# A decoder layer: the third norm's inverse deviation is moved from the normalisation into the row scales

**Trace summary.** The page is one execution under the profiler, slowest core; times in us unless marked ns, Lnnn a source line. Parts: engine busy times, 40 slices in busy tenths (PEclk is TensorE's granted clock), DMA queues, the critical chain, the costliest instruction groups (busy, mean ns, idle before and its releaser), DMA issues. The chain is left out here.

```text
span 560.8 us, 9511 instructions
## 1 busy us (share of the span) xinstructions
PE 533.3 (95%) x2716; PEld 432.1 (77%) x2716; DVE 435.7 (78%) x1124; ACT 256.7 (46%) x616; POOL 380.9 (68%) x489
## 2 busy tenths in 40 slices
PE   4799999999999999999999989999999999999963
PEld 3688888888878888888887668888888888888841
DVE  5877777776777587777766578999999998999881
ACT  5221222222245122222221344777777777777793
POOL 1566666666366456666565445599999999999677
PEclk9999999999999999999999989999999999999995
DMA  6610101106001001101110011222222222222112
GB/s 233 222 39 19 39 19 39 39 19 229 19 20 37 20 24 34 39 19 39 23 36 0 0 39 41 55 77 77 75 77 77 77 76 77 77 75 77 59 55 94
DMA packets 19597, 33.50 MB, mean 60 GB/s; under 512 B 3513, under 2 KB 3897, under 8 KB 19547
## 3 DMA queue, kind: packets, MB, share of 16 engines
q1 hardware_dynamic: 19547, 32.91, 18.3%
HBM read 24.51 MB, written 8.39 MB: 59 GB/s over the span
## 5 line engine op out<-in xcount | busy, mean ns | idle before, releaser
L988 PE MATMUL bank<-wkh,R 128*128 128x512 f32 x384 | 132.5, 407 | 2.4 <-DVE R L644 1.4
L988 PE MATMUL bank<-wqh,R 128*128 128x512 f32 x384 | 132.7, 407 | 0.0
L988 PE MATMUL bank<-R 128*128 128x512 f32 (+1 forms) x480 | 122.1, 395 | 2.8 <-DVE R L644 2.8
L988 PEld LDWEIGHTS bank<-R 128*128 128x128 f32 (+1 forms) x480 | 89.8, 188 | 24.2 <-DVE R L644 3.4
L309 POOL TENSOR_TENSOR F<-F 128x256 f32<-128x256 f32 x64 | 58.7, 917 | 51.7 <-DVE F L669 51.5
L988 PEld LDWEIGHTS bank<-wkh,R 128*128 128x128 f32 x384 | 73.8, 192 | 20.0 <-DVE R L644 1.8
L988 PEld LDWEIGHTS bank<-wqh,R 128*128 128x128 f32 x384 | 72.4, 189 | 15.2
L668 DVE TENSOR_TENSOR F<-bank,rope_s 128x512 f32<-128x512 f32 x64 | 44.1, 688 | 51.4 <-PE bank L988 51.4
L300 POOL TENSOR_TENSOR st<-st,consts 128x1 f32<-128x1 f32 x96 | 18.6, 194 | 87.3 <-DVE st L660 87.2
L988 PE MATMUL bank<-wkl,R 128*128 128x512 f32 x192 | 77.1, 402 | 0.0
L988 PE MATMUL bank<-wql,R 128*128 128x512 f32 x192 | 75.6, 394 | 0.0
(11 more groups left out here) (107 smaller groups left out, 999.9 us busy)
## 6 DMA issues: line engine op xcount, KB each, us to landing
xin<-in_x SPq DMA_DIRECT2D x64, 256.0 KB, 2.7
out<-yo SPq DMA_DIRECT2D x32, 256.0 KB, 2.0
q_x<-in_wk SPq DMA_DIRECT2D x4, 256.0 KB, 4.1
q_x<-in_wq SPq DMA_DIRECT2D x4, 256.0 KB, 5.7
q_x<-in_rhs_T SPq DMA_DIRECT2D x1, 1024.0 KB, 5.6
q_x<-in_wa_T SPq DMA_DIRECT2D x1, 1024.0 KB, 8.0
wv_s<-in_wv SPq DMA_DIRECT2D x1, 1024.0 KB, 5.5
wo_s<-in_wo SPq DMA_DIRECT2D x1, 1024.0 KB, 7.4
```

Of the source, the lines that this page charges most:

```text
L988: last = pe.matmul(ps, a(c), m(c), start=opens and c == 0 and k == 0, stop=closes and c == n - 1 and k == 2)
```

**Timings so far.**

| what | value |
|---|---|
| time, median of 3 (lowest to highest) | 561.69 (561.23 to 562.79) |
| the profiled execution's own time | 562.74 |
| its span | 560.8 |
| PE busy (share of the span) | 533.3 (95%) |
| DVE busy | 435.7 (78%) |
| POOL busy | 380.9 (68%) |
| ACT busy | 256.7 (46%) |
| PE busy in 310 to 340, where the halves meet | 26.75 of 30 |
| PE busy in 460 to 520, second half | 60.00 of 60 |
| PE busy in 540 to 561, the drain; granted clock | 9.40 of 21; 0.71 |

**Reference program.**

```python
def _layernorm(x, axis=-1, eps=1e-05):
    m = jnp.mean(x, axis=axis, keepdims=True)
    v = jnp.var(x, axis=axis, keepdims=True)
    return (x - m) / jnp.sqrt(v + eps)
...
def _L0_ffn_ref(lhs, rhs):
    lhs_scale = jnp.maximum(jnp.max(jnp.abs(lhs), axis=2, keepdims=True), 1e-12) / 127.0
    rhs_scale = jnp.maximum(jnp.max(jnp.abs(rhs), axis=0, keepdims=True), 1e-12) / 127.0
    q_lhs = jnp.clip(jnp.round(lhs / lhs_scale), -127.0, 127.0).astype(jnp.int8)
    q_rhs = jnp.clip(jnp.round(rhs / rhs_scale), -127.0, 127.0).astype(jnp.int8)
    acc = jax.lax.dot_general(q_lhs, q_rhs, (((2,), (0,)), ((), ())), preferred_element_type=jnp.int32)
    return acc.astype(jnp.float32) * lhs_scale * rhs_scale
...
x = x + attention(_layernorm(x))              # 16 heads, rope, relu(q), relu(k), no softmax
x = x + windowed(ctx_1024, _layernorm(x))     # 4 places of the context per row, softmax times a Gauss weight
x = x + _L0_ffn_ref(_layernorm(x), rhs)       # the third norm and the quantised product
```

**Change tried.** Ahead of the row maximum only the mean is subtracted. The maximum m of the centred row and the inverse deviation r give the scale max(m r, 1e-12); the integers are the centred row times 127 r / scale (a new VectorE operation, `input_scale`), and the factor 1/127 moves into the column scales `rsb`. The centring bias (`minus_mean`) depends on the statistics alone. The order of calls in `b_step` is new on all four compute engines, with some lags: `output` runs at lag 7 in place of 6, `integers_out` at 6 in place of 5, `denominators` at -2 in place of -3.

```diff
@@ -164,7 +164,7 @@
             P3_done cT_set P4_done hid_set z_set tz_set p_set n1_set s_set mx_set nb_set
             e_set sq_set g_set rs_set a_set P5_done aTh_set aTl_set P6_done cvh_set cvl_set x2_set
             bn3_done stats3 eps3 rstd3 norm3_set normed3
-            amax_set sc_set inv_set u_set P7_done nT_set P8_done y8_set y9_set out_set""".split()
+            amax_set sc_set inv_set us_set u_set P7_done nT_set P8_done y8_set y9_set out_set""".split()
         s = {n: sem(n) for n in names}
 
         def some(count):
@@ -366,17 +366,17 @@
             def b_step(i):
                 if has(i, -3):
                     head_products(i + 3)
-                if has(i, 3):
-                    norm_scale(3, i - 3, 0, "y8_set", i - 3 - 3)
+                if has(i, 7):
+                    output(i - 7)
                 if has(i, 0):
                     norm_scale(2, i, 0, "e_set", i - 3)
                 if has(i, 6):
                     column_scales(i - 6)
+                if has(i, 3):
+                    norm_scale(3, i - 3, 0, "y8_set", i - 3 - 3)
                 if has(i, -3):
                     normalise_q(i + 3)
-                if has(i, 6):
-                    output(i - 6)
-            run(a_step, middle, b_step, -3, 6)
+            run(a_step, middle, b_step, -3, 7)
 
 
         @block.scalar
@@ -404,7 +404,7 @@
                     ksum_out(0, psX)
                 if now == T + 1:
                     act.wait_ge(s["rsb_mm"], 1)
-                    act.activation(rsb[:, :], psX[:, :], ACT.Copy).then_inc(s["rsb_set"], 1)
+                    act.activation(rsb[:, :], psX[:, :], ACT.Copy, scale=1.0 / INT8_MAX).then_inc(s["rsb_set"], 1)
                 if now == T + 2:
                     rT_out(1)
                 if has(i, 0):
@@ -573,15 +573,15 @@
                 if t >= 1:
                     act.wait_ge(s["u_set"], t)
                     act.wait_ge(s["amax_set"], t)
-                act.activation(c3, q_x[:, t, :], ACT.Identity, bias=st[:, 2, t % 4, 5:6], scale=st[:, 2, t % 4, 3:4])\
+                act.activation(c3, q_x[:, t, :], ACT.Identity, bias=st[:, 2, t % 4, 5:6], scale=1.0)\
                     .then_inc(s["normed3"], 1)
 
             def quantise(t):
 
-                act.wait_ge(s["inv_set"], t + 1)
+                act.wait_ge(s["us_set"], t + 1)
                 if t >= 2:
                     act.wait_ge(s["P7_done"], t - 1)
-                act.activation(u3[t % 2], c3, ACT.Copy, scale=sm_[:, t % 4, 11:12], bias=ROUND).then_inc(s["u_set"], 1)
+                act.activation(u3[t % 2], c3, ACT.Copy, scale=sm_[:, t % 4, 12:13], bias=ROUND).then_inc(s["u_set"], 1)
 
             def integers_out(t):
 
@@ -601,34 +601,34 @@
                 if i == 0:
                     for c in range(DC):
                         m_hi(1, c, psY[c])
+                if has(i, 6):
+                    integers_out(i - 6)
                 if has(i, 2):
                     distances(i - 2)
+                if has(i, 5):
+                    quantise(i - 5)
+                if has(i, 2):
+                    exponent(i - 2)
+                if has(i, 2):
+                    gauss(i - 2)
                 if has(i, 1):
                     score_scale(i - 1)
-                if has(i, 2):
-                    gauss(i - 2)
-                if has(i, 2):
-                    exponent(i - 2)
-                if has(i, 5):
-                    quantise(i - 5)
                 if has(i, 1):
                     hidden(i - 1)
                 if has(i, 4):
                     last_norm(i - 4)
                 if has(i, -2):
                     qT_hi(i + 2)
-                if has(i, 0):
-                    x1T_out(i)
+                if has(i, 6):
+                    row_scale(i - 6)
                 if has(i, 1):
                     half_tanh(i - 1)
                 if has(i, 2):
                     attT_out(i - 2)
                 if has(i, 1):
                     position(i - 1)
-                if has(i, 6):
-                    row_scale(i - 6)
-                if has(i, 5):
-                    integers_out(i - 5)
+                if has(i, 0):
+                    x1T_out(i)
                 if i == -2:
                     ksum_out(1, psQ)
                     act.wait_ge(w_in["cn"], 16)
@@ -901,6 +901,12 @@
                 dve.wait_ge(s["P6_done"], t + 1)
                 dve.tensor_tensor(q_x[:, t, :], q_x[:, t, :], psW[:, :], ALU.add).then_inc(s["x2_set"], 1)
 
+            def minus_mean(t):
+
+                dve.wait_ge(s["stats3"], t + 1)
+                dve.tensor_scalar(st[:, 2, t % 4, 5:6], st[:, 2, t % 4, 0:1], -1.0, None, ALU.mult)\
+                    .then_inc(s["norm3_set"], 1)
+
             def row_maximum(t):
 
                 dve.wait_ge(s["normed3"], t + 1)
@@ -910,31 +916,44 @@
             def quant_scale(t):
 
                 dve.wait_ge(s["amax_set"], t + 1)
+                dve.wait_ge(s["rstd3"], t + 1)
                 if t >= 4:
                     dve.wait_ge(s["y8_set"], t - 3)
-                dve.tensor_scalar(sm_[:, t % 4, 10:11], sm_[:, t % 4, 9:10], 1e-12, 1.0 / INT8_MAX, ALU.max, ALU.mult)\
-                    .then_inc(s["sc_set"], 1)
+                dve.tensor_scalar(sm_[:, t % 4, 10:11], sm_[:, t % 4, 9:10], st[:, 2, t % 4, 3:4], 1e-12,
+                                  ALU.mult, ALU.max).then_inc(s["sc_set"], 1)
 
             def inverse_scale(t):
 
                 dve.wait_ge(s["sc_set"], t + 1)
                 dve.reciprocal(sm_[:, t % 4, 11:12], sm_[:, t % 4, 10:11]).then_inc(s["inv_set"], 1)
 
+            def input_scale(t):
+
+                dve.wait_ge(s["inv_set"], t + 1)
+                if t >= 4:
+                    dve.wait_ge(s["u_set"], t - 3)
+                dve.tensor_scalar(sm_[:, t % 4, 12:13], sm_[:, t % 4, 11:12], st[:, 2, t % 4, 3:4], INT8_MAX,
+                                  ALU.mult, ALU.mult).then_inc(s["us_set"], 1)
+
             def b_step(i):
-                if has(i, 2):
-                    above_window(i - 2)
-                if has(i, -2) and i > -2:
-                    inverse_denominators(i + 2)
-                if has(i, 2):
-                    below_window(i - 2)
                 if has(i, 5):
                     quant_scale(i - 5)
                 if has(i, 2):
-                    best_score(i - 2)
+                    above_window(i - 2)
+                if has(i, 4):
+                    minus_mean(i - 4)
                 if has(i, 5):
                     inverse_scale(i - 5)
-                if has(i, 4):
-                    norm_bias(3, i - 4, 0)
+                if has(i, 2):
+                    below_window(i - 2)
+                if has(i, -2) and i > -2:
+                    denominators(i + 2)
+                if has(i, 5):
+                    input_scale(i - 5)
+                if has(i, 2):
+                    best_score(i - 2)
+                if has(i, -2) and i > -2:
+                    inverse_denominators(i + 2)
                 if has(i, 2):
                     exponent_bias(i - 2)
                 if has(i, 0):
@@ -951,18 +970,16 @@
                     statistics(3, i - 3, "x2_set")
                 if has(i, 1):
                     hidden_sum(i - 1)
-                if has(i, 3):
-                    mean_variance(3, i - 3, "normed3")
                 if has(i, 0):
                     mean_variance(2, i, "e_set")
                 if has(i, 4):
                     row_maximum(i - 4)
-                if has(i, -3) and i > -3:
-                    denominators(i + 3)
+                if has(i, -2):
+                    qT_lo(i + 2)
+                if has(i, 3):
+                    mean_variance(3, i - 3, "normed3")
                 if has(i, 2):
                     attT_lo(i - 2)
-                if has(i, -2):
-                    qT_lo(i + 2)
                 if i == -2:
                     kv_mask(1)
                 if i == 0:
@@ -972,7 +989,7 @@
                         dve.wait_ge(s["cvh_set"], n + 1)
                         split_lo(cvl[:, n, :], cv[:, n, :], cvh[:, n, :], "cvl_set")
 
-            run(a_step, middle, b_step, -3, 5)
+            run(a_step, middle, b_step, -2, 5)
 
 
         @block.tensor
@@ -1224,14 +1241,14 @@
             def b_step(i):
                 if has(i, 1):
                     score_product(i - 1)
+                if has(i, 6):
+                    last_product(i - 6)
+                if has(i, 5):
+                    integer_transposes(i - 5)
                 if has(i, -2):
                     qn_transposes(i + 2)
                 if has(i, 0):
                     x1_transposes(i)
-                if has(i, 6):
-                    last_product(i - 6)
-                if has(i, 5):
-                    integer_transposes(i - 5)
                 if has(i, 2):
                     att_transpose(i - 2)
                 if has(i, -1):
```

**Predicted.** The prediction took TensorE to bound the steady stage; with steady stage and fill at zero and a small drain loss, it summed 561.7 + 0.3 to about 562 us, stating 561.9 us, range 559.0 to 565.0 us.

**Outcome.** New time over old: 1.004, so close to no change.

| kernel | median | lowest to highest | runs |
|---|---|---|---|
| before | 562.0 | 561.02 to 564.45 | 20 |
| changed | 564.34 | 562.24 to 567.03 | 20 |

The changed kernel takes 1.004 of the time before, 95% interval 1.0024 to 1.0055: slower by 2.3 us in the median and by 1.22 us in the lowest run. The predicted time was 561.9 us, the range 559.0 to 565.0 us. The time lies in the range; by the ratio itself the likeliest of the three cases, within 0.3%, did not come (the interval begins at 0.24%).

What follows compares the result with a forecast made beforehand.

Steps and rivals of the forecast that it cites:

- the three cases: Whole kernel's time against before: faster by over 0.3% (chance 0.27), within 0.3% (0.46), slower by over 0.3% (0.27).
- the fill: Fill: denominators one place later, up to +0.7 us, but no longer holding up the transposed queries' low part; called zero.
- TensorE sets the pace of the steady stage: Steady stage, 400 to 460 us: TensorE busy all 60 us, period 6.85 us; no matmul is taken away.
- nothing, give or take 1 us: Steady stage: 32 tiles cost or give nothing, give or take 1 us for the new order of TensorE's groups.
- The extra VectorE operation: Steady stage: about 0.2 us more per tile on VectorE, with room in its 0.57 us wait for TensorE.
- The inverse deviation is not on the drain's path, and the new scale is: Drain: no gain collected; the new scale adds 0.2 us for each of the last one to three tiles, +0.2 to +0.6 us.
- The range's slow end: Steady stage: a new wait of 0.1 us per tile would instead give 565 us.

**Why it came out slower, and where the prediction was right.**

**The main cause** is a move that has nothing to do with the norm: the row sums of the attention's denominators were called one lag later on VectorE. Put late in the kernel before, and nothing else changed, they cost 0.55% (565.64 against 562.76 us); put back for three tiles in the changed kernel, and nothing else, they leave it 0.16% faster than the kernel before (561.04 us, interval of the ratio 0.9969 to 0.9999). The new arithmetic in the old orders cost nothing that could be measured (ratio 0.9994, interval 0.9982 to 1.0007).

**The step that failed** was the fill. The prediction saw the denominators move, priced the move at up to 0.7 us, and then called it zero, since the low part of the transposed queries would no longer be held up. That release is real at first (0.62 us earlier for the first of these tiles, counted from the last query of the first half) but lies off the path: with the row sums put back in front of it, the fill was as short as in the old orders. TensorE's calls have the transposes of the next tile's queries ahead of the attention product; they wait for GpSimd's normalisation, it waits for the reciprocal, and the reciprocal now waits for the row sum, which earlier had run in VectorE's idle time. Each of two such waits grew by 0.74 us (1.21 to 1.95 and 1.86 to 2.60 us). The term was 1.5 us, not 0: in profiles without a fall of the clock in the fill, the stretch from the last query to the first sum of tile 2 took 30.9 us with late sums and 29.4 us with early ones.

**TensorE sets the pace of the steady stage: right.** Between 400 and 460 us it was busy for 59.73 of 60 us in the changed kernel too. The prediction's "nothing, give or take 1 us" came out as -0.5 us: 29 periods took 192.50 in place of 193.00 us. With the new arithmetic in the old orders they took 193.02 us, so the gain comes with the orders. The extra VectorE operation went into idle time, as forecast.

**The inverse deviation is not on the drain's path, and the new scale is: right in mechanism.** From the start of the last normalisation to the last quantisation the loop of the one buffer took 2.18 in place of 549.85 - 547.89 = 1.96 us: +0.2 us, at the lower end of the +0.2 to +0.6 us. What the whole drain lost is of that order (26.12 to 26.37 us in the profiles), but profiles of kernels with the changed kernel's drain scatter between 26.15 and 26.76 us, and those with the old one between 26.12 and 26.85 us, so it isn't resolved. Part of the new 0.2 us is given back by the normalisation itself, which takes 0.72 in place of 0.81 us with a constant scale.

The Trainium skill, page "ScalarE: Activation LUTs", section "What ACT_TABLE_LOAD costs", says that each per-partition pointer operand adds about 93 ns to an ACTIVATE with immediate scale and bias; the 0.09 us between 0.81 and 0.72 us agree.

**The sum.** Fill +1.5, steady -0.5, drain +0.2: +1.2 us, which is what the lowest runs show (562.24 against 561.02 us). The median rose by 2.3 us. The prediction had no term for the rest: TensorE's clock. In the changed kernel's profiled execution it fell to 1.2 GHz for some 3.5 us behind a wait of 1.98 us early in the first half, and that cost 1.6 us; a second profile of it shows no such fall and none of that loss. With products that nobody reads in the drain alone, which hold the clock there, the changed kernel's runs stand in steps of about 1.5 us that follow the mean granted clock (562.2 us at 0.998, 566.7 us at 0.990), as none to three such falls would give. With products that nobody reads in that wait and in the two of the fill the median fell from 564.34 to 562.66 us and the spread from 4.4 to 1.0 us; with products in the fill's waits alone it stayed at 564.53 us, of which 0.5 to 1.0 us more than usual lay outside the profiled span.

The Trainium skill, page "TensorE: Matmul & The Clock Gate", section "What's actually happening", says that the throttled state is the default and activity releases it, and that the monitor's window runs free of the kernel's start, so that the point at which the clock changes varies. That agrees with the same first half at 1.00 in some profiles and at 0.50 between 24 and 26 us in others; no run here tells it from other reasons.

**Luck.** That the time came to lie inside the stated range is partly luck. The range's slow end stood for a new wait of 0.1 us per tile in the steady stage, and the steady stage became shorter; the rise came from the fill, which the sum had at zero, and from the clock, which it did not have.

**What stays open.** Why the changed kernel loses the clock more often than the kernel before, though its first half has the same orders. Only profiled executions show where the clock fell ahead of the drain: early in the first half in five of the eight of kernels with the new orders and no products there, in none of the three with the old orders, in none of the three with products there; and in the fill in one, of the kernel before. So few profiles don't settle it. That the falls follow from the longer waits of the fill is argued, not shown: putting the row sums late in the kernel before, which changes the second half alone, widened the spread of its runs to 4.8 us (563.78 to 568.6 us), against 3.1 us in the runs of the kernel before beside it; but no profile of a kernel with the longer waits shows a fall there, and the one fall in the fill stands behind the shorter wait of 1.86 us. The kernel before with products in its waits kept a spread of 1.8 us (561.42 to 563.26 us); 1.3 us of it are in the span, the rest is time outside it that no trace shows.

**What to carry to other kernels.**

Where a change comes with a new order of calls, price the fill and the drain separately for every call that moved, also those that have nothing to do with the change: in a stage bound by one engine the steady part forgives a later call, and the fill can pay its full length each time that the bound engine waits for it (here 0.74 us twice, for a row sum of 0.69 us). A call that is moved late in a software pipeline can keep its old place for the first few tiles alone; here that turned 0.4% lost into 0.16% won, and moving the reciprocal with it into 0.39%. When medians differ by less than the spread of one kernel, compare the lowest runs and the traces by stretches between the same events, since one drop of the clock (1.6 us) is worth more here than the change itself (1.2 us).

**What the runs showed of the hardware.**

- Behind a wait of TensorE of 1.98 us the granted clock fell to 0.50 for about 3.5 us in one profile of the changed kernel and stayed at 1.00 behind one of 1.96 us in the other. The length of the waits alone doesn't decide it: in the kernel before, with waits of 1.02 and 1.98 us in the same place against 0.76 and 1.98 us in the profile with the fall, it stayed at 1.00 too.
- Where the clock was held in the drain, the times of one kernel stood in steps of about 1.5 us with the mean granted clock (0.998, 0.995, 0.993, 0.990).
- With seven products of 128x512 that nobody reads in that wait, the clock stayed at 1.00 there in three profiles of three; with more of them in the fill's waits the changed kernel's times repeated within 1.0 us (the kernel before's within 1.8 us), and with the fill's waits shortened and the drain filled instead, within 0.2 us (558.03 to 558.23 us, five runs).
- Products that nobody reads in the fill's waits made the time outside the profiled span longer, by 0.5 to 1.0 us in all five runs of one kernel; why, no trace shows.
- Full clock in the drain made it the same length in three profiles (the last output addition began 26.05 to 26.07 us after the last first sum), in place of 26.15 to 26.76 us in six profiles of the same drain without it; GpSimd's operations of 1.27 us then stand one behind the other.
